# Kernel study: moving the second half's projections ahead of router products, and splitting expert 1's low weights by a negated copy and an adding DMA

### Which function is being tuned?

```python
h = silu(patches @ W1 + b1) @ W2 + b2
x = layernorm(h)
Bu = x @ B_w.T;  proj = Bu @ C_w.T
h = h + sigmoid(x @ gate_w.T + gate_b) * exclusive_scan(sigmoid(log_decay), proj)
x = layernorm(h)
rh = gelu(x @ rW1 + rb1)
probs = softmax(rh @ rW2 + rb2)            # top 2 of 4 experts
for e in range(4):
    xi = x * token_mask[..., e:e + 1]
    yo = gelu(xi @ We1[e] + be1[e]) @ We2[e] + be2[e]
    out = out + yo * combine_w[..., e:e + 1]
h = h + out
```

### Which lines change?

The second half's projections and sums come before `router_low(0)` and `router_low(1)` on TensorE, which needs other PSUM banks for them (`PB`, `SB`, `T2B`, `RB`). VectorE makes the low part of the second half's transposed h before that of the first half's transposed xn. Both VectorE subtractions for expert 1's low down weights go: ScalarE writes the negated high part (`w2e_invert`) and GpSimd issues an adding DMA. The adds of parts are now (1, 0), (2, 0), (2, 1), (1, 1), and `gather(0)` stands behind all four on GpSimd. On TensorE the second half's router products are reordered around the counts and the table, and the filler products are moved. The first down projection waits for the sums of four adding DMAs instead of two. (The piece argument of GpSimd's `w2e_low` changes nothing as it is called.)

```diff
@@ -267,11 +268,11 @@
     def bf(ap):
         return ap.bitcast(f32)
 
-    PB = (4, 5, 6, 7, 2, 3, 6, 7)
-    SB = (0, 1, 4, 5)
+    PB = (4, 5, 6, 7, 2, 3, 4, 5)
+    SB = (0, 1, 0, 1)
     T1B = ((0, 1), (4, 5))
-    T2B = ((0, 1), (2, 3))
-    RB = (6, 7, 1, 2, 6, 7, 1, 4)
+    T2B = ((0, 1), (4, 5))
+    RB = (6, 7, 3, 2, 6, 7, 1, 4)
 
     with nc.Block() as block:
 
@@ -336,17 +337,19 @@
                 if q == 3:
                     ins.then_inc(w1e_ok, 1)
 
...
-            def w2e_add(part):
+                if hc % 4 == 3:
+                    ins.then_inc(w2e_pool_ok, 1)
+
+            def w2e_add(e, part, negated):
 
                 s = slice(4 * part, 4 * part + 4)
-                pool.wait_ge(w2e_negated, part + 1)
-                nc.gpsimd.dma_start(w2e_lo[:, 2, s], we2[2].rearrange("(c p) n -> p c n", p=P)[:, s, :],
+                pool.wait_ge(negated, part + 1)
+                nc.gpsimd.dma_start(w2e_lo[:, e, s], we2[e].rearrange("(c p) n -> p c n", p=P)[:, s, :],
                                     accum_op=ALU.add).then_inc(w2e_summed, 16)
 
             def rw1_low(c):
@@ -375,8 +378,10 @@
             w2e_low(0)
             w2e_low(1)
             inverse_deviation(3)
-            w2e_add(0)
-            w2e_add(1)
+            w2e_add(1, 0, w2e_inverted)
+            w2e_add(2, 0, w2e_negated)
+            w2e_add(2, 1, w2e_negated)
+            w2e_add(1, 1, w2e_inverted)
 
             pool.wait_ge(idx_a_ok, 1)
             pool.wait_ge(xn_stored[0], 16)
@@ -501,6 +506,12 @@
                 hi_part(w2e_hi[:, 2, s], w2e_raw[:, 2, s], w2e_rounded)
                 act.wait_ge(w2e_rounded, part + 1)
                 nc.scalar.activation(w2e_lo[:, 2, s], bf(w2e_hi[:, 2, s]), ACT.Copy, scale=-1.0).then_inc(w2e_negated, 1)
+
+            def w2e_invert(part, n):
+
+                s = slice(4 * part, 4 * part + 4)
+                act.wait_ge(w2e_hi_ok, n)
+                nc.scalar.activation(w2e_lo[:, 1, s], bf(w2e_hi[:, 1, s]), ACT.Copy, scale=-1.0).then_inc(w2e_inverted, 1)
 
             def normalise(k, count):
 
@@ -563,28 +574,30 @@
             xT_high(0)
             hT1_copy(1)
             w2e_high(1, 0)
-            router(0)
-            router(1)
             w1e_high(3, 1)
+            w2e_invert(0, 1)
             gates(4)
             w2e_high(0, 0)
             gates(5)
             w2e_high(0, 1)
             gates(6)
             gates(7)
+            router(0)
+            router(1)
             w2e_negate(0)
             router(2)
-            w2e_high(1, 1)
             router(3)
             normalise(1, 2)
             xT_high(1)
             w2e_negate(1)
             router(4)
+            w2e_high(1, 1)
+            router(5)
+            w2e_invert(1, 4)
+            router(6)
             w2e_high(3, 0)
-            router(5)
+            router(7)
             w2e_high(3, 1)
-            router(6)
-            router(7)
             for k in range(2):
                 act.wait_ge(h2_stored[k], 16)
 
@@ -827,15 +840,14 @@
             embedded(3)
             statistics(2, h_ok)
             variance(1, statistics(3, h_ok))
+            hT1_low(1)
             xT_low(0)
-            hT1_low(1)
 
             def w2e_low(e, part, n):
                 s = slice(4 * part, 4 * part + 4)
                 dve.wait_ge(w2e_hi_ok, n)
                 lo_part(w2e_lo[:, e, s], w2e_raw[:, e, s], w2e_hi[:, e, s], w2e_dve_ok)
 
-            w2e_low(1, 0, 1)
             project(4)
             project(5)
             project(6)
@@ -941,7 +953,6 @@
                                      lead(first[:, 1:E], NA), ALU.is_ge))
                 then(V.tensor_reduce(ef_a[:, :], reach_a[:, :, :], AX.X, ALU.add))
                 V.tensor_copy(e_of_tile[:, 0:NA], ef_a[:, :]).then_inc(emap_a_ok, 1)
-                w2e_low(1, 1, 4)
                 dve.wait_ge(table_a_done, 1)
                 for idx in (gather_idx, scatter_idx):
                     V.tensor_scalar(idx[:, 0:NA], bank[0][:, 0:NA], -1.0, None, ALU.add).then_inc(idx_a_ok, 1)
@@ -1301,8 +1312,6 @@
                     pe.wait_ge(wcat_ok, 2)
                 if g == 2:
                     pe.wait_ge(pt_ok, 1)
-                if g >= 6:
-                    pe.wait_ge(rh_ok, g - 5)
                 for c in range(DC):
                     pe.wait_ge(hT1_lo_ok, DC * k + c + 1)
                     ins = three(bank[PB[g]][:, :], hT1_hi[:, k, c, rows(g % 4)], hT1_lo[:, k, c, rows(g % 4)],
@@ -1312,6 +1321,8 @@
             def sum_up(b):
 
                 pe.wait_ge(weighted_ok, 2 * b + 2)
+                if b == 2:
+                    pe.wait_ge(xT_ok, DC)
                 T.matmul(bank[SB[b]][:, :], lower[:, :], weighted[:, 2 * b:2 * b + 2, :].rearrange("p g n -> p (g n)"),
                          start=True, stop=True).then_inc(summed_done, 1)
 
@@ -1319,6 +1330,8 @@
 
                 k, rc = divmod(n, RC)
                 pe.wait_ge(rh_ok, n + 1)
+                if n == 0:
+                    pe.wait_ge(h2_ok, 3)
                 for g in range(GH):
                     ins = T.matmul(bank[2 * k][:, g * E:(g + 1) * E], rh[rc][:, rows(g)],
                                    vec[:, V_RW2 + rc * E:V_RW2 + (rc + 1) * E], start=rc == 0 and g == 0,
@@ -1332,8 +1345,8 @@
                 if n == 0:
                     pe.wait_ge(gate_ok, 4)
                     pe.wait_ge(rw1_ok, DC)
-                if n == 3:
-                    pe.wait_ge(gate_ok, 5)
+                if n == 2:
+                    pe.wait_ge(gate_ok, 6)
                 o = slice(rc * P, (rc + 1) * P)
                 dst = bank[RB[n]][:, :]
                 if n == 2:
@@ -1381,38 +1394,42 @@
             transpose_h(1)
             router_high(0)
             router_high(1)
-            router_low(0)
-            router_low(1)
             project(4)
             project(5)
             project(6)
             project(7)
             sum_up(2)
+            sum_up(3)
+            router_low(0)
+            router_low(1)
+            router(2)
             logits(0)
-            sum_up(3)
-            router(2)
+            router(3)
             logits(1)
-            router(3)
+            keep_warm(3, 7)
             logits(2)
             logits(3)
             pe.wait_ge(gate_ok, G)
-            keep_warm(3, 7)
             transpose_xn(1)
-            keep_warm(4, 6)
+            keep_warm(2, 7)
+            router_high(4)
             pe.wait_ge(mask_a_ok, 1)
             T.matmul(bank[0][:, 0:E], cst[:, C_TRI:C_TRI + P], incl[:, 0, :, GH - 1], start=True, stop=True)
             T.matmul(bank[0][:, E:2 * E], cst[:, C_ONES:C_ONES + P], incl[:, 0, :, GH - 1], start=True,
                      stop=True).then_inc(counts_a_done, 1)
-            router(4)
-            router(5)
+            router_high(5)
+            router_low(4)
+            router_low(5)
+            router(6)
             logits(4)
             for a in range(2 * GH):
                 pe.wait_ge(onehot_a_ok, a // GH + 1)
                 ins = T.matmul(bank[0][:, 0:NAP], ohlo_a[:, a, :], tabrhs_a[:, a, :], start=a == 0, stop=a == 2 * GH - 1)
             ins.then_inc(table_a_done, 1)
-            router(6)
+            router_high(7)
             logits(5)
-            router(7)
+            router_low(7)
+            keep_warm(1, 7)
             logits(6)
 
             def second_counts():
@@ -1545,8 +1562,8 @@
             turn_in(3)
             turn(1)
             pe.wait_ge(w2e_pool_ok, 2)
-            pe.wait_ge(w2e_dve_ok, 4)
-            pe.wait_ge(w2e_summed, 32)
+            pe.wait_ge(w2e_dve_ok, 2)
+            pe.wait_ge(w2e_summed, 64)
             down_proj(0)
             up_proj(3)
             turn(2)
```

More of the change, by code:

```diff
@@ L229, in tower @@
     w2e_hi_ok, w2e_pool_ok, w2e_dve_ok = sem("w2e_hi_ok"), sem("w2e_pool_ok"), sem("w2e_dve_ok")
+    w2e_inverted = sem("w2e_inverted")
     w2e_rounded, w2e_negated, w2e_summed = sem("w2e_rounded"), sem("w2e_negated"), sem("w2e_summed")
@@ L337, in w1e_low, with w2e_low @@
                     ins.then_inc(w1e_ok, 1)
-            def w2e_low(part):
+            def w2e_low(part, pieces=range(4)):
                 pool.wait_ge(w2e_hi_ok, 1 + part + 1)
-                for hc in range(4 * part, 4 * part + 4):
+                for hc in pieces:
+                    hc += 4 * part
                     ins = nc.gpsimd.tensor_tensor(w2e_lo[:, 0, hc], w2e_raw[:, 0, hc], bf(w2e_hi[:, 0, hc]), ALU.subtract)
-                ins.then_inc(w2e_pool_ok, 1)
-            def w2e_add(part):
+                if hc % 4 == 3:
+                    ins.then_inc(w2e_pool_ok, 1)
+            def w2e_add(e, part, negated):
                 s = slice(4 * part, 4 * part + 4)
-                pool.wait_ge(w2e_negated, part + 1)
-                nc.gpsimd.dma_start(w2e_lo[:, 2, s], we2[2].rearrange("(c p) n -> p c n", p=P)[:, s, :],
+                pool.wait_ge(negated, part + 1)
```

(1 more changed line is left out.)

### Where does the old version spend its time?

One profiled execution on the slowest core, in us unless ns is written; L12 is line 12 of the kernel. 1 busy time (PEld: TensorE's weight loads), 2 busy tenths in 40 slices (PEclk: granted clock), 3 DMA queues, 4 the chain that ended last, 5 costly groups with the idle time before them and its releaser, 6 DMA issues.

```text
span 206.4 us, 4045 instructions
## 1 busy us (share of the span) xinstructions
PE 194.8 (94%) x1291; PEld 172.5 (84%) x1291; DVE 137.5 (67%) x354; ACT 114.6 (55%) x216; POOL 93.9 (45%) x95
## 2 busy tenths in 40 slices
PE   7899999999999999999999999999999999999930
PEld 2687877778788878989877999999999999999930
DVE  0777988497879779999535851865748375674500
ACT  4688576968669372613613673645738274573400
POOL 0000799999962521054475533727082543305060
PEclk9999999999999999999999999999999999999996
DMA  5999990599989710000343413305142240404021
GB/s 154 347 333 380 409 402 13 174 354 355 416 288 202 125 54 25 0 3 25 54 76 51 79 10 45 52 25 79 25 44 61 24 77 5 52 3 51 3 29 22
DMA packets 17236, 25.46 MB, mean 123 GB/s; under 512 B 1760, under 2 KB 13408, under 8 KB 17088
## 3 DMA queue, kind: packets, MB, share of 16 engines
q1 hardware_dynamic: 12368, 19.15, 26.8%
q0 software_dynamic: 4704, 6.03, 18.7%
q10 hardware_dynamic: 144, 0.01, 0.1%
HBM read 20.34 MB, written 4.85 MB: 122 GB/s over the span
## 4 chain that ended last, share of the span: by engine, by line
PE 73%; DVE 15%; issue 2%; DMA 2%; ACT 2%; POOL 1%; SPq 1%; ACTq 0%; DVEq 0%
PE bank L1195 18%; PE bank L1196 17%; PE bank L1197 17%; PE bank L1255 3%; PE bank L1222 2%; PE bank L1223 2%; PE bank L1217 2%; DVE oh_lo L1041 2%; DMA w_raw<-in_w 2%; PE bank L1315 2%; PE bank L1323 2%; DVE hpre L1086 1%; DVE stats L721 1%; PE bank L1499 1%; DVE hT_lo L703 1%
## 5 line engine op out<-in xcount | busy, mean ns | idle before, releaser
L408 POOL DMA_INDIRECT out_rows<-y_w,scatter_idx x19 | 30.6, 1608 | 52.4 <-DVE y_w L1110 42.1
L635 ACT ACTIVATE pT_raw<-bank,be_cols 128x256 f32<-128x256 f32 x48 | 20.2, 471 | 31.1 <-PE bank L1197 31.1
L1195 PE MATMUL bank<-w2e_hi,pT_hi 128*128 x96 | 27.7, 288 | 0.1
L1197 PE MATMUL bank<-xp_hi,w1s_lo 128*128 128x256 f32 x96 | 27.2, 283 | 0.0
L1195 PE MATMUL bank<-xp_hi,w1s_hi 128*128 128x256 f32 x96 | 27.2, 283 | 0.0
L1196 PE MATMUL bank<-xp_lo,w1s_hi 128*128 128x256 f32 x96 | 27.2, 283 | 0.0
L1197 PE MATMUL bank<-w2e_hi,pT_lo 128*128 x96 | 27.1, 283 | 0.0
L1196 PE MATMUL bank<-w2e_lo,pT_hi 128*128 x96 | 27.1, 283 | 0.0
L334 POOL TENSOR_TENSOR w1e_lo<-w1e_raw,w1e_hi 128x256 fp32r<-128x256 f32 x32 | 23.8, 783 | 0.0
L1110 DVE SCALAR_TENSOR_TENSOR y_w<-bank,slot_w,b_w 128x256 f32<-128x256 f32 x19 | 9.1, 481 | 18.6 <-PE bank L1197 13.6
L1131 DVE CAST pT_hi<-pT_raw 128x512 fp32r<-128x512 f32 x24 | 10.3, 429 | 16.6 <-ACT pT_raw L635 16.6
(11 more groups left out here) (235 smaller groups left out, 509.2 us busy)
## 6 DMA issues: line engine op xcount, KB each, us to landing
w1e_raw<-in_we SPq DMA_DIRECT2D x4, 1024.0 KB, 11.1
w2e_raw<-in_we SPq DMA_DIRECT2D x4, 1024.0 KB, 9.2
x_raw<-in_xT SPq DMA_DIRECT2D x12, 256.0 KB, 4.9
be_bc<-in_be SPq DMA_DIRECT2D x1, 2048.0 KB, 9.6
out_rows<-h SPq DMA_DIRECT2D x2, 512.0 KB, 7.9
xn_rows<-xn SPq DMA_DIRECT2D x2, 512.0 KB, 8.1
w2e_lo<-in_we POOLq DMA_DIRECT2D x2, 512.0 KB, 6.9
w_raw<-in_w SPq DMA_DIRECT2D x6, 128.0 KB, 4.2
```

What stands on the lines that cost most here:

```text
L408: nc.gpsimd.indirect_dma_start(out=out[:, :], out_offset=bass.IndirectOffsetOnAxis(ap=scatter_idx[:, j:j + 1], axis=0), in_=y_w[q % 4][:, ...
L635: ins = nc.scalar.activation(pT_raw[:, 2 * b + c, :], bank[4 + b][:, c * 2 * P:(c + 1) * 2 * P], ACT.Gelu, bias=be1_cols[:, bass.ds(e, 1), ...
L1195: T.matmul(dst, st_hi, mv_hi, start=first, stop=False)
L1197: return T.matmul(dst, st_lo, mv_hi, start=False, stop=last)
```

### How long did it take before?

| | |
|---|---|
| measured times, us | 214.57, 208.71, 215.09 (median 214.57) |
| the profiled execution's own time | 208.2 us |
| its span | 206.4 us |
| TensorE busy | 194.8 us (94%) |
| VectorE busy | 137.5 us (67%) |
| ScalarE busy | 114.6 us (55%) |
| GpSimd busy | 93.9 us (45%) |
| granted TensorE clock, mean | 0.992 |

### Did it help?

Slower: a run takes 3.0% more time than it did.

The changed kernel is slower: 214.84 us (214.74 to 216.25, six executions), and the ratio to the kernel before is 1.030, with an interval of 1.027 to 1.033. The profiled executions took 214.74 us after and 208.2 us before, and their spans are 212.9 and 206.4 us.

What follows compares the result with a forecast made beforehand. TensorE was taken to bound the changed stretch; the saving was eaten by the late gather and some 1.4 us lost, profiled 208.2 to about 209.6 us. From the earlier median, the time was put at 215.0 us, between 208.5 and 217.5.

Steps and rivals of the forecast that it cites:

- The gain: TensorE, second half: projections start about 1.4 us earlier, but only filler and a short wait are gained, about 0.6 to 0.8 us.
- VectorE's index arithmetic for the gather: VectorE ahead of the gather: a second subtraction goes, which could bring the gather forward by about half a us.
- The gather stands behind the add: GpSimd's queue: the first gather's packets stand behind the last adding DMA's 512 KB, landing at about 74.0 us.
- Its size: Add ready about 67.9, at least 5.8 us from issue; transposes about 74.0 instead of 72.63, some 1.4 us lost.
- The clock: TensorE: keeps its clock where slower executions lose it, part of the strongest opposite case, 209.0 us; no separate chance.
- A second chain: First up projection: predicted a little after the first gathered tile's transposes (72.63 us before); no wait for VectorE's low part named.
- The time: Whole kernel: 215.0 us, between 208.5 and 217.5, with the earlier median at the upper end of 208.71 to 215.09.
- The chance of 0.68: Whole kernel: a change within 2%, chance 0.68; faster by over 2% had 0.17, slower by over 2% 0.15.

### Why the prediction hit the time and missed the size

The main cause of the loss is the new way of making expert 1's low weights: this part of the change put alone on the kernel before took 214.98 us, as much as the whole change (214.84 us), against 208.75 us. It has at least two ways to cost, adding DMAs ahead of the first gather in GpSimd's queue and ScalarE work in a new order, and the runs don't split the loss between them. In the profiled execution of the changed kernel the fourth adding DMA (expert 1's second part) makes TensorE wait 3.72 us for the gathered rows of the first expert tile, and TensorE's clock falls in the wait. The first tile's transposes come 3.95 us later than before, and the products behind them take 2.43 us more. That is 6.4 of 6.5 us. It is not the whole cause: with that DMA moved behind the second gather the wait was 0.67 us, and the kernel still took 215.31 us.

**The gain.** The prediction had TensorE start the second half's projections sooner, and 0.6 to 0.8 us saved by the second half's transposes of xn. They start at 60.63 us against 60.60 us before, in an execution that was 0.54 us late from its beginning: 0.5 us saved. That step nearly holds. VectorE's index arithmetic for the gather was to be half a us sooner. Its last row starts at 69.09 against 68.72 us, which is 0.2 us sooner when the late beginning is taken off; it was of no use, since GpSimd could not issue the gather before the add.

**The gather stands behind the add.** This was the prediction's main mechanism: the gather's packets wait in GpSimd's queue behind the 512 KB of the fourth adding DMA. It was right. In four traces with the add ahead of it, the first gather landed 0.3 to 0.4 us after the add, whenever that was (75.6, 76.15, 76.3 and 75.4 us for the add). With the add moved behind the second gather, the same bytes moved, the gather landed 4.0 and 3.8 us after its issue instead of 6.0. The Trainium skill, in "DMA: Bandwidth & Descriptors", section "Two DMAs through the same engine are not ordered", says that within one queue of one DMA engine descriptors start in order, though pipelined; the traces agree, with 6.0 against 4.0 us. No run gave the add another queue, so they don't tell the queue's order from the load on the DMA engines.

**Its size was too small, and this is the first step that failed.** The prediction's sum had the add issued at 67.9 us and landed 5.8 us later, and the first tile's transposes at 74.0 us, 1.4 us later than before. The add was issued at 68.95 us, as 0.54 us came from the late beginning and 0.6 us from the changed order of TensorE, which puts a router high product and the counts ahead of the low product that ScalarE waits for (its gelu came at 65.50 us instead of 64.36 us). And it took 7.2 us, where the prediction had taken the smaller of two landings before, 5.8 us; the other was 8.0 us. In the three other traces with the add ahead of the gather it took 7.2, 7.8 and 5.9 us, so that 5.8 us was the low end of a spread and not its middle. So the transposes came 3.95 us later and not 1.4 us: 0.54 us of late beginning, 0.90 us of later issue of the gather and 2.51 us more from its issue to the transposes.

**The clock was left out of the sum, and this is the second.** In the changed kernel TensorE stood idle from 72.9 to 76.6 us; the granted clock fell to 0.50 at 75.4 us and rose at 82.0 us, and the same products took 7.00 instead of 4.57 us. With 18 more filler products in that wait, the profiled execution kept the clock at 1.00, had its transposes as late (76.70 us) and took 212.38 instead of 214.74 us. So in these traces the late gather comes to 3.4 us and the clock to 2.4 us; the median with the filler, 214.5 us, doesn't confirm the second figure. The prediction named the clock only as something that might be kept. The Trainium skill, in "TensorE: Matmul & The Clock Gate", section "What's actually happening", puts the clock down to a gate that is set by how busy the engine has been; the trace with the filler agrees, as filler alone held it at 1.00. Other traces are not explained by idle time: in a kernel with filler all through the stretch and the add behind the second gather the clock fell at 71.2 us, after 5 us in which TensorE was busy throughout.

**A second chain was left out, and this is the third.** The prediction took the first up projection to follow the gathered tile's transposes. It needs the tile's low part from VectorE as well, and that stands behind expert 3's last subtraction, which waits for a rounding that the change moves behind ScalarE's last router gelu (72.01 instead of 66.47 us). In four traces with no long wait for the gather the low part started 2.87 or 2.88 us after the start of that subtraction, and in a fifth, with the add behind the second gather, 4.34 us after it. In the changed kernel the subtraction starts at 73.09 us. By these rows the low part could not have started before 75.96 us, an estimate, against 77.80 us as measured and 73.54 us before. So, by the same estimate, an earlier gather alone could have won about 1.8 us at most, and not 3.4 us. No run put ScalarE's order back.

**The time was met by luck, through the spread.** The sum said 208.2 to 209.6 us for the profiled execution, and that execution took 214.74 us, a loss four to five times as large. The prediction's 215.0 us is near the measured 214.84 us because it started from the upper end of the three times measured before, 208.71, 214.57 and 215.09 us, and took the ratio as near 1. Of 42 executions of the kernel before in this study 24 lie from 208.16 to 208.90 us, and all six of the changed kernel lie at 214.74 us or more. The kernel before loses its clock too, but seldom: of the 36 executions timed beside the experiments, 21 took at most 208.90 us, with a mean granted clock of 0.985 to 0.992, and five took 214.28 us or more, with 0.945 to 0.960; the six of the changed kernel had 0.952 to 0.974. The prediction's 215.0 us lies among the executions with a lost clock, and it counted no such loss to the change. The chance of 0.68 on a change within 2% therefore went to the wrong side, and slower by over 2%, which happened, had 0.15.

**What stays open.** Taking the wait away did not bring the time back. With the add behind the gathers the kernel took 215.31 us, with the clock at half in two stretches, from 60.7 to 63.9 and from 74.2 to 84.4 us. With three adding DMAs, expert 1's second part on VectorE again, it took 212.61 us, with the clock at half from 72.9 to 79.7 us though TensorE waited just 0.5 us. With eight filler products more it was 211.51 us. With three adding DMAs and TensorE's old order of the router products it was 214.9 us, and no wait for the gather. On the kernel before with the new way for expert 1's low weights alone, the clock fell at 67.7 us, after rows of TensorE that equal those of the kernel before within 0.1 us.

So the clock falls at various places between 60 and 75 us without a long wait, and why it does so in the changed kernels and seldom in the kernel before was not found. One difference was not tried alone: the DMA engines moved more data from 60 to 70 us (258 and 217 GB/s after, 217 and 178 before). No profiled execution had the add behind the gathers and the clock at 1.00 throughout. Two without a trace, with filler, had a mean clock of 0.990 and took 212.75 and 213.00 us, where the profiled one with the add ahead and more filler had 0.989 and took 213.10 us. So the cost of the wait rests on the traces and was not won back in a time. The Trainium skill, in "TensorE: Matmul & The Clock Gate", section "What's actually happening", also says that the gate's measuring doesn't restart with the kernel, so that where a transition falls varies. That could lie behind the two traces with equal rows and a different clock, and behind executions of one kernel that differ by 3 us and more, but no run shows it.

### What carries over to other kernels?

A transfer that the critical path waits for should not stand in one queue behind a large one that nobody needs yet: the landing to add up is that of the large one, and its size from the middle of the landings seen and not the smallest. Before the whole wait is counted as loss or gain, look for the input of the next step that would come last without it: here it was VectorE's, held up by a rounding moved on ScalarE. When a change leaves TensorE idle for some us, add the fall of its clock to the wait; here it was 2.4 us in the one pair of traces that tells them apart. And when a kernel's own times spread by 3%, predict the ratio from like executions, and the time from that.

### What did the runs show of the hardware that was not expected?

Added work may have made a kernel faster: with 8 filler products more, about 1.7 us of TensorE's time, the median was 211.51 instead of 212.61 us, with the reservations given above (four and twelve executions, of which two at 216 us).

And the clock fell without a long wait. In six traces it fell at 60.3, 60.7, 67.7, 70.0, 71.2 and 72.9 us, and in one of them again at 74.2 us; in the 5 us before each fall TensorE never waited for more than 0.7 us at a time, and before those at 60.3 and 71.2 us it was busy throughout. The fall at 67.7 us came behind rows of TensorE that in another trace, with the same products at the same times, kept 1.00. With the clock at half, the products of 128x512 took 0.63 instead of 0.40 us and groups of eight with 4 columns 1.70 instead of 0.95 us.
